# Layer 0 attention: both halves of a head group weighed in one unit, TensorE's other jobs moved to the units between

**Profiler page.** The page is one execution under the profiler, slowest core; times in us unless marked ns, Lnnn a source line. Parts: engine busy times, 40 slices in busy tenths (PEclk is TensorE's granted clock), DMA queues, the critical chain, the costliest instruction groups (busy, mean ns, idle before and its releaser), DMA issues. The chain is left out here.

```text
span 1353.5 us, 38128 instructions
## 1 busy us (share of the span) xinstructions
PE 1071.2 (79%) x12376; PEld 808.5 (60%) x12376; DVE 809.8 (60%) x1668; ACT 799.8 (59%) x1892; POOL 615.5 (45%) x918
## 2 busy tenths in 40 slices
PE   4359998588999798899987344999857888978885
PEld 3349998355565455556554244999824655655553
DVE  4676664568777577777751357666436664755641
ACT  4845555057777677777776342655514665656663
POOL 6256553023455456555665416655303242444443
PEclk9999999579999899999998555999958898989997
DMA  6402222322332222232200340222212122222210
GB/s 181 113 24 69 70 69 47 93 56 58 85 77 58 58 57 65 67 85 68 57 20 9 94 109 16 71 69 68 55 47 63 44 64 66 55 62 64 52 48 20
DMA packets 144615, 86.43 MB, mean 64 GB/s; under 512 B 16547, under 2 KB 138037, under 8 KB 144469
## 3 DMA queue, kind: packets, MB, share of 16 engines
q1 hardware_dynamic: 135828, 66.72, 18.9%
q0 software_dynamic: 8640, 17.71, 5.6%
HBM read 30.06 MB, written 15.60 MB: 34 GB/s over the span
## 5 line engine op out<-in xcount | busy, mean ns | idle before, releaser
L1424 DVE TENSOR_REDUCE at_maxima<-ps 128x2 f32<-128x512 f32 (+1 forms) x576 | 371.7, 683 | 226.3 <-PE ps L1117 223.9
L1313 ACT ACTIVATE at_probs<-ps 128x512 f32<-128x512 f32 x576 | 320.8, 598 | 108.8 <-PE ps L1117 104.2
L1116 PE MATMUL ps<-tables 64*128 64x256 bf16 (+1 forms) x2304 | 229.6, 260 | 128.9 <-DMA stack<-at_pieces 62.3
L1117 PE MATMUL ps<-stack 62*128 62x256 bf16 (+3 forms) x3072 | 265.6, 255 | 2.4 <-issue 2.4
L717 ACT ACTIVATE ex_hid<-ps,ex_w 128x128 f32<-128x128 f32 x568 | 162.0, 368 | 120.3 <-PE ps L690 111.2
L1116 PEld LDWEIGHTS ps<-tables 64*128 64x128 bf16 x2304 | 91.7, 96 | 229.7 <-issue 193.9
L646 POOL DMA_INDIRECT ex_rows<-xn_rows,ex_ids_now x142 | 143.7, 1012 | 110.4 <-PE ps L681 68.7
L1117 PEld LDWEIGHTS ps<-stack 62*128 62x128 bf16 (+1 forms) x3072 | 167.1, 99 | 13.7 <-issue 2.6
L750 DVE COPY ex_w<-weights 128x1156 f32 x142 | 109.3, 769 | 103.8 <-issue 102.8
L1005 POOL DMA_INDIRECT at_chosen_y<-list_out,at_slot x128 | 130.1, 1017 | 55.3 <-issue 29.0
L690 PE MATMUL ps<-ex_rowsT,ex_w 128*128 128x128 f32 x1136 | 154.8, 281 | 0.0
(11 more groups left out here) (188 smaller groups left out, 1504.2 us busy)
## 6 DMA issues: line engine op xcount, KB each, us to landing
stack<-at_pieces SPq DMA_DIRECT2D x192, 128.0 KB, 2.7
stack<-at_pieces SPq DMA_DIRECT2D x192, 64.0 KB
list_out<-ex_result SPq DMA_DIRECT2D x142, 64.0 KB, 1.5
weights<-in_L_w SPq DMA_DIRECT2D x4, 1024.0 KB, 5.6
weights<-in_L_w SPq DMA_DIRECT2D x16, 256.0 KB, 6.6
xn_rows<-xn SPq DMA_DIRECT2D x8, 512.0 KB, 3.3
ex_rows<-xn_rows,ex_ids_now POOLq DMA_INDIRECT x142, 2.6
x<-in_L_attn_x SPq DMA_DIRECT2D x4, 512.0 KB, 6.1
```

The lines of the kernel that those rows point to most:

```text
L1116: return nc.tensor.matmul(fine(bank, j), R.eye[tile, j, :], mask[tile], start=(j == 0), stop=True, skip_group_check=(j > 0))
L1117: return nc.tensor.matmul(bank[:, j - 2, :], left(j - 2)[tile], right(j - 2)[tile], start=False, stop=True, skip_group_check=True)
L1313: nc.scalar.activation(probs[:, (n // 3) % 2, n % 3, i * 512:(i + 1) * 512], t_bank[i], ACT.Exp, scale=SCALE).then_inc(t_free, 1)
L1424: nc.vector.tensor_reduce(by_half[:, h0:h0 + heads, a], s_bank[i].rearrange("p (m k) -> p m k", k=P * (late + 1)), AX.X, ALU.max).then_inc ...
```

**Old kernel.**

- time, median of 3 (lowest to highest): 1352.85 us (1350.19 to 1357.64)
- the profiled execution, span: 1353.5 us
- busy share of the span: PE, DVE, ACT, POOL: 79%, 60%, 59%, 45%
- products with probs of L1207, whole kernel: 1536
- one exponential, L1313 (two a unit): 598 ns
- one row maximum, L1424 (two a unit): 683 ns
- one copy of a group's weighed values, L1318: 591 ns

**Task.**

```python
att1 = softmax(where(causal, einsum('bhqd,bhkd->bhqk', q1, k1) * scale, -inf))
att2 = softmax(where(causal, einsum('bhqd,bhkd->bhqk', q2, k2) * scale, -inf))
att = att1 - lam * att2                              # lam: one number per head
y = einsum('bhqk,bhkd->bhqd', att, v)                # 16 values per head
y = (y - mean(y)) / sqrt(var(y) + EPS) * (1 - LAMBDA_INIT)
s = y.transpose(0, 2, 1, 3).reshape(B, T, 2 * C) @ c_w
```

**Patch.** In layer 0 the two parts of a group are both weighed in the group-after's first unit (0, 3, 6, 9), not one in it and one in the next. Most of TensorE's other jobs move to a unit without weighing. The division of the second softmax goes from unit 4 to 5, the logarithm of the variances from 9 to 10, and VectorE's splitting of q and k into bf16 pieces from units 8, 9, 10 to 9, 10, 11. Layer 1 keeps its order. `DIVIDE` and `SPLIT` are VectorE's work, `LOG` is ScalarE's.

```diff
     if layer == 0:
-        ORDER = (("rows", 0), ("out", 1), ("turn10", 2), ("turn11", 3), ("v", 5), ("qk0", 6), ("qk1", 7),
-                 ("shift", 8), ("turn00", 9), ("turn01", 10))
-        DIVIDE = {4: 1, 11: 0}
+        ORDER = (("rows", 1), ("out", 2), ("turn10", 2), ("turn11", 4), ("v", 5), ("qk0", 7), ("qk1", 8),
+                 ("shift", 8), ("turn00", 10), ("turn01", 10))
+        DIVIDE = {5: 1, 11: 0}
         SILU = 6
-        LOG = 9
+        LOG = 10
         AHEAD = 4
-        SPLIT = {8: (0,), 9: (1,), 10: (2,)}
+        SPLIT = {9: (0,), 10: (1,), 11: (2,)}
         SPLIT_AHEAD = 3
...
+            def parts_at(n):
+
+                if layer:
+                    return (n % 3,) if n % 3 < 2 else ()
+                return (0, 1) if n % 3 == 0 else ()
+
...
-                    if n < 2 and has(step, "last"):
-                        weigh(step - 1, 1 - par, GROUPS - 1, n)
-                    if has(step, "now") and n >= 3 and n % 3 < 2:
-                        weigh(step, par, n // 3 - 1, n % 3)
+                    for part in parts_at(n):
+                        if n < 3 and has(step, "last"):
+                            weigh(step - 1, 1 - par, GROUPS - 1, part)
+                        if n >= 3 and has(step, "now"):
+                            weigh(step, par, n // 3 - 1, part)
```

**After the run.** New time over old: 0.9954, so close to no change.

| | before | after |
|---|---|---|
| time, median of 16 each | 1353.18 us (1347.88 to 1359.89) | 1347.42 us (1343.27 to 1352.21) |
| ratio after / before | | 0.9954, 95% interval 0.9938 to 0.9970 |
| the profiled execution, span | 1353.5 us | 1346.1 us |

The account below looks back on a forecast made before the run. The prediction took TensorE to bound the kernel with few gaps. Stops of 1.7 to 1.9 us in place of 2.1 save some 0.3 us a step, 5 us over 16 steps, giving 1347 us, range 1334 to 1361 us.

Parts of the forecast that it names:

- What bounds the kernel: Where the change acts in layer 0, TensorE was said to bound the kernel with few gaps, a step taking about 28.6 us.
- The other 26.5 us: The part of a step outside TensorE's stops: claimed as its own work, 26.5 us, unchanged by the change.
- The stops would shrink by 0.3 us a step: TensorE's waits in a step, units 9 to 1: claimed 1.7 to 1.9 us in place of 2.1 us.
- The stop ahead of unit 9: TensorE's 0.44 us wait before unit 9: claimed to be covered by qk1, now in unit 8.
- the one ahead of unit 10: TensorE's 0.84 us wait before unit 10: claimed to go, as the first split leaves unit 8 and its maxima come in time.
- The stop ahead of unit 0: TensorE's wait before unit 0: claimed to grow from 0.86 to about 1.0 us, as ScalarE enters unit 11 later.
- The new one ahead of unit 1: TensorE's wait before unit 1: estimated at 0.5 us, from late maxima of unit 0 after VectorE's work in unit 11.
- The 0.2 us for the output product behind the rows' copy: Output product placed right behind the rows' copy: claimed to cost about 0.2 us a step.
- the 1.9 us of the other bound: Upper end of the predicted sum of TensorE's stops in a step, 1.7 to 1.9 us.
- Layer 0's steps taken as 16 like ones: Layer 0's pipeline: some 0.3 us saved a step was taken as 5 us over 16 steps.
- The way to the other side: ScalarE unpaused units 5 to 11, VectorE's unit 11 pile: stops before units 0 and 1 total 3 us, 1367 us; no separate chance.

**Why the prediction was right in the time and wrong in the way.**

The predicted 1347 us met the measured 1347.42 us (before: 1353.18 us), and the direction was right. That the number met is luck. The main cause of the gain is one that the prediction had ruled out: TensorE does the same products in 1.03 us less a step, mainly since jobs that follow one another without scores between them take less. Of the 13.6 us that this and an odd step in the middle save, the two ends of the pipeline, which the prediction left out, take back 7.4 us.

- **What bounds the kernel.** Right. TensorE is busy for 90% of a steady step of layer 0 before the change (25.63 of 28.42 us) and for as much after it (24.60 of 27.37 us).
- **"The other 26.5 us are TensorE's own work, and the change neither adds nor removes any of it."** This is the step that failed. The work was 25.63 us and fell to 24.60 us with the same number of products, at a granted clock of 1.00 both times. By kind of job, the weighings take 0.41 us less a step, the turns 0.19, the projections, the output product and the other transposes 0.38, the scores 0.05. Of the 0.38 us, 0.15 us are only the 0.07 to 0.08 us each that the projection of v and the shift counted more while a stop stood behind them, and the pairs of weighings lose as much by stops behind them. Two weighings back to back take 1.44 us where two lone ones take 2 times 0.79 us. With the two halves kept in one unit but set apart by scores, the busy time went back up by 0.94 us a step, 0.55 us of it in the weighings and 0.38 us in the scores now broken up, and the kernel took 1356.23 us, no better than the kernel before. With the two turns of unit 10 set apart, it rose by 0.14 us a step.
- **The stops would shrink by 0.3 us a step.** Wrong in sum: TensorE's idle time is 2.79 us a step before and 2.77 us after. The stop ahead of unit 9 went, and the one ahead of unit 10 halved from 0.84 to 0.43 us, where I had it gone. The stop ahead of unit 0 fell to 0.59 us, where I had 1.0 us. The new one ahead of unit 1, behind VectorE's division and split, is there, but 1.00 us long and not 0.5 us. The 0.2 us for the output product behind the rows' copy came from no row; that product and the turn behind it take 0.18 us less than before. With it the terms add up to 1.7 us, and nothing stands behind the 1.9 us of the other bound.
- **Layer 0's steps taken as 16 like ones.** They are not alike, and the ends were left out. In the traces thirteen steps from the first store of the shift to the fourteenth save 13.6 us, of which 3.1 us are in the middle one alone, with a long stop of its own; the filling of the pipeline gives 4.0 us back and the draining 3.3 us. The filling's share is shown: with the projections of q and k and the splits at their old places in the three filling steps alone, the kernel took 1341.47 us, ratio 0.9893, and its filling 43.1 in place of 47.7 us. The draining's share is not settled: TensorE's clock falls to its lower level in different places from kernel to kernel, and the same code took 108.1 and 104.8 us there.
- **The way to the other side, ScalarE without a pause and VectorE's pile, 0.9 us a step more of stops.** It did not happen in this kernel, but it was close. The new order of the jobs without the paired weighings took 1382.62 us. Where the clock stayed at 1.00 it had 24.75 us of work a step, 0.88 us less than the kernel before, but 4.34 us of idle time, and after some of its stops the clock fell to the lower level for about 3 us. The paired weighings without the new order took 1365.21 us, with 25.42 us of work and 3.66 us of idle time. Each half of the change by itself makes the kernel slower. The order brings most of the shorter work and opens stops ahead of units 1, 7 and 10; the second weighing of a pair, 0.65 us long, falls into these stops and shortens them by about that much.

So the number was right because an underestimated gain of the steady step (0.3 us, in truth 1.05 us) met about 7 us of costs at the ends that were taken as nothing.

**What to carry to other kernels.**

In a stretch that TensorE bounds, count what its products cost in their neighbourhood, not one by one: two weighings back to back were 0.14 us a pair cheaper here, and over a whole step such savings came to 1.03 us, while the stops in sum did not change. Compare busy and idle time over a whole number of steps of the pipeline, since a short window counts badly and a stop that goes at one place can come back at another; and compare steps at the same granted clock. A change in two parts should be tried part by part: here each alone was slower, and one filled the stops that the other opened. A change of the steady order should be tried apart from filling and draining: the old places in three filling steps brought at least as much again as the change itself, 1341.47 us (ratio 0.9893) against 1347.42 us (0.9954).

**What the runs showed of the hardware that was not expected.**

- A weighing (16 products on 32 columns each) is 0.79 us long to the next job's start when it stands alone, and two together are 1.44 us; the weight loader sat idle for 0.21 us ahead of 35 of 48 lone weighings, and not ahead of the second of a pair.
- The same 20 score products took 1.02 us behind a stop of 0.44 us and 0.88 us directly behind another job, in each of six steps of the two kernels.
- A VectorE multiplication with two SBUF inputs took 1.42 and 1.47 us in place of 0.69 us when it ran beside GpSimd's multiplication of 128x512 values and the copy behind it.
- With the new order alone, TensorE's granted clock was at its lower level for about 3 us after stops of 1.69 to 2.57 us in four of six steps, and a step with such a stretch took 30.3 to 30.9 us in place of 29.0 to 29.2 us; after the stops of 1.0 us in the changed kernel it stayed at 1.00. Where both splits stood in unit 10, it fell after three of six stops of 1.84 to 2.03 us.
